# Selective scan with a top-k expert layer: a cast and its transfers placed later, and one wide bias product

## The diff under test

The cast to `bc_mid` of the next sequence moves on ScalarE from between the GELUs of the second quarter to behind the decays made in it. GpSimd makes `bc_lo` in the third quarter, after its second state, instead of at the end of the second. The three transfers into `bcs`, all queued in the second quarter before, go out in the second, third and fourth. The bias of the expert's second layer (`b2`) was one product of 256 columns for each of the two sequences of a unit; now one product of 512 columns, with the bias row read twice, starts the whole bank.

```diff
--- before.py
+++ after.py
@@ -327,15 +327,21 @@
             for part in range(4):
                 residual(part)
 
-            def move_parts(nb, par, used):
+            def move_high(nb, par, used):
 
                 held(all_done, nb)
                 sp.dma_start(c_rows[nb - 1], bc_all[BC - N:BC, :]).then_inc(c_out, 16)
                 held(hi_done, nb)
                 held(b_ready, used)
                 sp.dma_start(bcs[0:32, par], bc_hi[64:96, :]).then_inc(hi_moved, 16)
+
+            def move_mid(nb, par):
+
                 held(mid_done, nb)
                 sp.dma_start(bcs[32:64, par], bc_mid[64:96, :]).then_inc(mid_moved, 16)
+
+            def move_low(nb, par):
+
                 held(lo_done, nb)
                 sp.dma_start(bcs[64:96, par], bc_lo[64:96, :]).then_inc(lo_moved, 16)
 
@@ -347,7 +353,9 @@
                 sp.dma_start(c_all[:, u % 2], c_rows[u // SLOTS:u // SLOTS + 1, first:first + STEPS, :]
                              .broadcast_to([P, STEPS, T])).then_inc(c_in[u % 2], 16)
 
-            move_parts(1, 0, 0)
+            move_high(1, 0, 0)
+            move_mid(1, 0)
+            move_low(1, 0)
             load_c(0)
             for part in range(4, HALF // UB):
                 residual(part)
@@ -361,7 +369,11 @@
                     if there(u + 1, NU):
                         load_c(u + 1)
                     if sl == 1 and there(b + 1, NB):
-                        move_parts(b + 2, (m + 1) % 2, b * N)
+                        move_high(b + 2, (m + 1) % 2, b * N)
+                    if sl == 2 and there(b + 1, NB):
+                        move_mid(b + 2, (m + 1) % 2)
+                    if sl == 3 and there(b + 1, NB):
+                        move_low(b + 2, (m + 1) % 2)
                     if sl != 0:
                         continue
                     if there(b + 2, NB):
@@ -485,7 +497,7 @@
                             take_du(b + 2, (m + 1) % 2, (j * 2 + (m + 1) // 2 + 1) * 16)
                         if sl == 1 and i == 0 and there(b, NB) and there(b + 1, NB):
                             take_rest(b + 2)
-                        if sl == 1 and i == 3 and there(b, NB) and there(b + 1, NB):
+                        if sl == 2 and i == 1 and there(b, NB) and there(b + 1, NB):
                             take_lo(b + 2)
                         if i == 0:
                             if there(u + 2, NU):
@@ -676,8 +688,6 @@
                             take_yrow(0, b * 2 - 1, b * 16 - 16)
                         if pair == 1 and sl == 3 and there(b, NB) and there(b + 1, NB):
                             skip_term((m + 1) % 2, (j * 2 + (m + 1) // 2 + 1) * 16, b * N + 1)
-                        if pair == 1 and sl == 1 and there(b, NB) and there(b + 1, NB):
-                            take_mid(b + 2)
                         if pair == 2 and there(u + 1, NU):
                             take_ext(k + 1, u + 2, u * 4)
                     if sl == 2 and there(b, NB) and there(b + 1, NB):
@@ -694,6 +704,7 @@
                         if sl == 0:
                             take_bc(b + 2)
                         if sl == 1:
+                            take_mid(b + 2)
                             take_z(b + 2, (m + 1) % 2, 0)
                     if sl == 3 and there(b - 1, NB):
                         take_yrow(1, b * 2, b * 16 - 16)
@@ -1089,11 +1100,14 @@
                                     pe.wait_ge(w2_in[e2], j * 16 + 16)
                             c = (q - 4) // 2
                             o = bank_l[k % 2][:, c * D:(c + 1) * D]
-                            if q % 2 == 0:
-                                nc.tensor.matmul(o, ones3[:], b2_all[:, expert_of(u - 1) * D:expert_of(u - 1) * D + D], start=True, stop=False)
+                            if q == 4:
+                                e = expert_of(u - 1)
+                                nc.tensor.matmul(bank_l[k % 2][:].rearrange("p (c d) -> p c d", c=UB), ones3[:],
+                                                 b2_all[:, e * D:e * D + D][:, None, :].broadcast_to([3, UB, D]),
+                                                 start=True, stop=False)
                             for f in range(4 * (q % 2), 4 * (q % 2) + 4):
                                 i = nc.tensor.matmul(o, hid[:, (k - 1) % 2, f, c * K:(c + 1) * K], w2_sb[:, le2, f],
-                                                     start=False, stop=(f == FC - 1))
+                                                     start=False, stop=(f == FC - 1 and c == UB - 1))
                             if q == 7:
                                 i.then_inc(down_done, 1)
                         if q == LATE:
```

## The computation

```python
# scan: x here is the normalised input
deltaBC = x @ W_deltaBC.T
delta, Bmat, Cmat = jnp.split(deltaBC, [64, 80], axis=-1)
delta = softplus(delta @ W_dt.T + b_dt)
deltaA = jnp.exp(delta[..., None] * A)
BX = delta[..., None] * Bmat[:, :, None, :] * x[..., None]
_, hs = jax.lax.associative_scan(_combine, (deltaA, BX), axis=1)
y = jnp.einsum('blds,bls->bld', hs, Cmat) + D * x
...
# experts: b = 32 sequences, E = 8, K = 128 tokens each, F = 1024
G, I = jax.lax.top_k(Sm, K)
ex = jnp.take_along_axis(x[:, None, :, :], I[..., None], axis=2)
h1 = gelu(jnp.einsum('bekh,ehf->bekf', ex, W1) + b1[None, :, None, :])
out = jnp.einsum('bekf,efh->bekh', h1, W2) + b2[None, :, None, :]
new_x = zeros.at[..., I].add(G[..., None] * out)
```

## Baseline

| | before |
|---|---|
| time, median of 3 | 2570.74 us (2570.37 to 2574.43) |
| profiled execution: its time, its span | 2570.78 us, 2569.1 us |
| VectorE busy | 2429.4 us (95%) |
| TensorE busy (weight loads apart) | 2362.7 us (92%) |
| GpSimd busy | 2200.3 us (86%) |
| ScalarE busy | 1958.2 us (76%) |
| granted TensorE clock, mean of the span | 0.973 |

### Profiler output for the unedited kernel

How to read it: one execution, slowest core, us unless ns; L and a number is a source line. 1 busy time by engine, 2 the same in 40 slices (tenths; PEclk the granted TensorE clock), 3 DMA queues, 4 the chain that set the end, 5 groups by cost and what they waited for, 6 DMA issues and landing times. The chain is left out here.

```text
span 2569.1 us, 32727 instructions
## 1 busy us (share of the span) xinstructions
PE 2362.7 (92%) x10412; PEld 1776.6 (69%) x10412; DVE 2429.4 (95%) x2092; ACT 1958.2 (76%) x3436; POOL 2200.3 (86%) x1258
## 2 busy tenths in 40 slices
PE   6747999999989999999999999999999999999996
PEld 2315777777767777777777777777777777777775
DVE  5599999999989999999999999999999999999995
ACT  6646787878777878787778788777777878777783
POOL 4325999989989999999999899899988899999996
PEclk9968999999999999999999999999999999999998
DMA  9983455344544444444444444444445344354343
GB/s 338 366 309 122 130 169 143 108 125 98 136 99 136 105 135 101 124 109 110 133 113 129 111 110 125 100 131 116 129 96 144 99 119 121 93 148 99 88 103 54
DMA packets 143768, 342.10 MB, mean 133 GB/s; under 512 B 16784, under 2 KB 101872, under 8 KB 126960
## 3 DMA queue, kind: packets, MB, share of 16 engines
q1 hardware_dynamic: 71728, 239.11, 26.3%
q0 software_dynamic: 70656, 100.70, 21.6%
q10 hardware_dynamic: 1216, 0.23, 0.0%
HBM read 251.89 MB, written 101.71 MB: 138 GB/s over the span
## 5 line engine op out<-in xcount | busy, mean ns | idle before, releaser
L481 POOL TENSOR_TENSOR ysum<-ysum,prod 128x1024 f32<-128x1024 f32 x480 | 1297.8, 2704 | 96.9 <-DVE prod L898 93.7
L889 DVE TENSOR_TENSOR_SCAN bank_x<-decay,bank_x 128x1024 f32<-128x1024 f32 x512 | 1169.8, 2285 | 0.0
L1079 PE MATMUL bank_l<-ext,w_sb 128*128 128x256 f32 x4096 | 965.1, 382 | 29.4 <-ACT og L668 19.6
L1095 PE MATMUL bank_l<-w_sb,hid 128*128 128x256 f32 x4096 | 991.2, 393 | 0.0
L1079 PEld LDWEIGHTS bank_l<-ext,w_sb 128*128 128x128 f32 x4096 | 758.8, 191 | 191.5 <-ACT og L668 32.4
L1095 PEld LDWEIGHTS bank_l<-w_sb,hid 128*128 128x128 f32 x4096 | 767.5, 193 | 162.4 <-issue 38.8
L832 DVE TENSOR_TENSOR bank_x<-du,bank_b 128x1024 f32<-128x1024 f32 x512 | 617.8, 1207 | 55.2 <-PE bank_b L994 55.2
L625 ACT ACTIVATE hid<-bank_l,b_all 128x256 f32<-128x256 f32 x1024 | 430.6, 475 | 295.5 <-PE bank_l L1079 294.9
L616 ACT ACTIVATE decay<-delta,a_sb 128x511 f32<-128x511 f32 x1024 | 640.0, 707 | 1.2
L898 DVE TENSOR_TENSOR prod<-bank_x,c_all 128x1024 f32<-128x1024 f32 x512 | 621.8, 1214 | 0.1
L500 POOL DMA_INDIRECT out<-og,idx_all x256 | 409.3, 1599 | 49.1 <-POOL ysum L481 37.3
(11 more groups left out here) (94 smaller groups left out, 1646.5 us busy)
## 6 DMA issues: line engine op xcount, KB each, us to landing
c_all<-c_rows SPq DMA_DIRECT2D x128, 1024.0 KB, 5.4
w_sb<-in_w SPq DMA_DIRECT2D x32, 1024.0 KB, 8.9
decay<-in_x SPq DMA_DIRECT2D x32, 512.0 KB, 6.5
xn_rows<-decay POOLq DMA_DIRECT2D x32, 512.0 KB, 5.9
xn_cols<-delta SPq DMA_DIRECT2D x32, 512.0 KB, 5.5
xnt<-xn_cols SPq DMA_DIRECT2D x32, 512.0 KB, 6.7
out<-yrow POOLq DMA_DIRECT2D x32, 512.0 KB, 7.1
ex<-xn_rows,idx_all POOLq DMA_INDIRECT x256, 2.8
```

What stands on the lines that cost most here:

```text
L481: nc.gpsimd.tensor_tensor(ysum[:, m % 2], first, prod[:, i], ALU.add).then_inc(sum_done, 1)
L889: nc.vector.tensor_tensor_scan(bank_x[:, s % 2], decay[:, k % 2, i].rearrange("p c t -> p (c t)"), bank_x[:, s % 2], 0.0, ALU.mult, ALU.ad ...
L1079: i = nc.tensor.matmul(bank_l[(q + k) % 2][:, (f % 2) * UT:(f % 2 + 1) * UT], w1_sb[:, e2, hc, f * P:(f + 1) * P], ext[:, k % 2, hc], star ...
L1095: i = nc.tensor.matmul(o, hid[:, (k - 1) % 2, f, c * K:(c + 1) * K], w2_sb[:, le2, f], start=False, stop=(f == FC - 1))
```

## Measured

Run time went down by 2.5%.

| | before | after |
|---|---|---|
| time, median of 4 | 2570.61 us (2570.37 to 2574.43) | 2508.59 us (2505.83 to 2510.19) |
| ratio, with its 95% interval | | 0.9754 (0.9737 to 0.9771) |
| profiled span | 2569.1 us | 2504.1 us |
| VectorE busy | 95% | 97% |
| TensorE busy | 92% | 94% |

What follows compares the result with a forecast made beforehand. Vector was taken to bound the steady part. 2570.74 us less 55.2 us of its waits for bank_b gave 2515.5 us; 8.5 us for waits that stay made 2524 us, range 2514 to 2548 us.

Steps and rivals of the forecast that it cites:

- the cast's stall goes and Vector gains: Scalar's cast to bc_mid, moved behind the decays, no longer waits for bc_rest; Vector's 55.2 us of waits go.
- The floor of 2515.5 us: Kernel time without Vector's waits for TensorE's spread of B into bank_b: 2570.74 - 55.2 = 2515.5 us.
- 6 to 12 us of Vector's waits would stay: Vector's waits expected to remain in the quarters where TensorE also projects and expands: 6 to 12 us.
- 31 batches of about 1.8 us: One stall per batch, ahead of the down projection's bias, was taken to make up Vector's 55.2 us of waits.
- the wide bias matters because TensorE is close behind: One 512-column bias product saves 13 us of TensorE over 128 units, adding to its slack of about 38 us.
- the 0.1 us per unit: Estimated TensorE saving from one bias product of 512 columns in place of two of 256.
- the later bc_lo and transfers cost nothing: bc_lo and two later transfers keep most of a quarter before the next batch's first spread; no new wait counted.
- The danger that the cast would hold up the z evictions: Cast ahead of z evictions delays TensorE's second expansion; 2.0 us per batch beyond the gain means near 2580 us; slower 0.04.

## Review

### Why the direction was right and the size was not

**The main cause.** ScalarE applies GELU to the expert's up projections in four pairs. Its cast to bc_mid stood between the second and third pair and waited for GpSimd's bc_rest, 127.5 us in 32 casts. The third pair was late, and TensorE's down projection writes the bank that this pair reads, so TensorE stood 62.6 us for GELUs in front of its bias product. Vector, which bounds the loop, then waited for TensorE's spread of B into bank_b. With the cast alone put behind the decays, the bias, bc_lo and the transfers all as before, the kernel took 2509.81 us against 2574.44 us for the kernel before in the same comparison (ratio 0.9743; the whole change has 0.9754), and the loop from Vector's first scan to its last took 2268.6 us, the same as with the whole change. That the place of the wait matters and not the wait itself: with the cast only one pair of GELUs later, Scalar still waited 70.1 us for bc_rest, and the kernel took 2513.91 us.

**That the cast's stall goes and Vector gains: right.** The prediction read the chain from the idle time of the cast, of TensorE in front of the bias, and of Vector. Vector's waits for bank_b went from 55.2 us to none.

**The floor of 2515.5 us: wrong, by about 7 us.** The prediction subtracted the 55.2 us that the profile records as Vector's idle time. The recorded idle time starts at the recorded end of the scan, but an undisturbed product starts about 0.1 us before that end. By start to start the 70 waits cost 61.9 us. 2570.6 - 61.9 is 2508.7 us, and 2508.59 us was measured; that the two agree to 0.1 us is in part luck, as the runs of the changed kernel spread from 2505.83 to 2510.19 us.

**That 6 to 12 us of Vector's waits would stay, because TensorE is close behind and also projects and expands: wrong.** None stayed, not even with the two narrow bias products in the otherwise changed kernel (2508.71 us, with no wait of Vector for bank_b). The waits of Vector in the quarter behind the stall, 0.77 and 0.36 us in one batch, looked like that quarter's own load. They were the tail of the stall: TensorE came out of it late, and its next two spreads were 5.33 and 4.92 us apart where Vector's undisturbed step takes 4.44 us. With the narrow products and no stall these spreads are as far apart (5.34 and 4.92 us), but TensorE enters them with lead enough, and its shortest lead in the loop is 0.98 us.

**How the two misses add up.** The forecast of 2524 us was 15.4 us too high: some 6.7 us from the floor and 8.5 us from the waits that were to stay. Had only the floor been off, the time would have come out at 2517.3 us, and had only the waits been off, at 2515.5 us, both inside the range of 2514 to 2548 us. The two together put it outside.

**What one stall costs: the prediction named only the idle time, and took one size for all.** It spread the 55.2 us over 31 batches of about 1.8 us, though the batch that it showed has 2.6 us of waits. There are two kinds. In 12 places of the loop before, the granted clock stood at 0.50 (1.2 GHz) behind the idle time, and the same 16 products took 5.41 us, in the batch shown, instead of 3.72. A usual stall of TensorE of about 1.9 us cost Vector 2.9 us with the clock down (10 of them) and 1.2 us at full clock (17); the difference is 17 us of the gain. Two more places at half clock lie behind two longer stalls. The changed kernel has no such stretch past the loop's start. The Trainium skill, "TensorE: Matmul & The Clock Gate", section "HAM oscillation — how this bites in real kernels", tells of a kernel in which TensorE waits between its bursts and starts the next one throttled each time. The trace agrees in part: the clock fell behind 12 of 29 such waits and not each time, and in the batch shown PEclk was still 1.00 through the wait, then 0.76 and 0.50 over the work behind it.

**That the wide bias matters because TensorE is close behind: the saving was right, its worth was not.** The wide product takes 0.31 us from its start to that of the next product, the two narrow ones took 0.42, and the difference is the 0.1 us per unit that the prediction estimated. With the cast moved it is worth nothing: without it the ratio to the kernel before is 0.9741, with it 0.9754, and the loop takes 2268.6 us either way. With the cast in its old place, which the prediction did not consider, it made the kernel 1.44% slower (2612.86 us against 2574.44): TensorE came earlier to the stall, idled 2.50 us in place of 1.88, and ran at half clock in 26 stretches instead of 12. The same wide product issued twice brought the time back to that of before (ratio 0.9991), and the narrow ones issued twice made the kernel 0.4% faster than before (2560.82 us against 2571.37), with 2 stretches at half clock.

**That the later bc_lo and transfers cost nothing: right.** With the cast alone moved, and bc_lo and the transfers in their old places, the loop is as long, so they bring nothing either. The danger that the cast would hold up the z evictions did not come: in the changed kernel TensorE waits for them once, for 2.0 us, ahead of the loop. With the cast among the GELUs, but one pair later, it waited for them 25 times for about 0.6 us without any cost to Vector, and for 3.7 and 2.7 us in the two batches in which bc_rest was late; these two are what Vector lost there.

**What stays open.** Of two stalls of 1.86 and 1.88 us in the same kernel, one was followed by a stretch at half clock and the other was not, and the wide bias issued twice has a longer idle time than the kernel before (2.05 us) with fewer such stretches (10). So the idle time's length alone does not decide it. The falls are not scattered, though: in the kernel before, nine of the ten come behind the bias products at 818.5, 1037.1 and 1255.7 us, at 1402.0, 1620.6 and 1839.2 us, and at 1989.1, 2207.7 and 2426.3 us, in each group every third batch, 218.6 us apart. When the idle time comes seems to count beside how long it is; no run here was made to show it.

### What to carry to other kernels

When one engine's small instruction waits for another, look at what stands behind it in program order: here 0.6 us of cast held the GELUs, the GELUs held TensorE, and TensorE held the engine that bounds the loop. A cast that is needed much later goes behind the work that others wait for. To size such a gain, measure starts against the starts of an undisturbed step, not the recorded idle time. Look for half clock behind each idle stretch of TensorE, and don't take waits shortly after a stall for a separate cause. A saving on an engine just before a stall mostly lengthens the stall, and here it cost time through the clock.

### What the runs showed of the hardware that was not expected

- With TensorE stalled once per batch, less TensorE work (the bias as one product of 512 columns in place of two of 256) made the kernel slower by 1.44%, and more (the narrow products issued twice) made it faster by 0.4%. Where the clock held, the order was the usual one (0.9 us lost per batch against 1.3 us), so it is the granted clock that turns it: 16 fp32 products of 256 columns took 3.72 us at full clock, 5.41 us with a part at half, and 6.58 us with nearly all at half.
- Behind idle times of TensorE of about 1.9 us its granted clock fell in 10 places of one run, and behind 17 others of the same length it held.
- In the kernel before, Vector's instructions start 0.08 to 0.10 us ahead of the recorded end of the one before, so each wait costs that much more than it records: the 70 waits for bank_b, 55.2 us as recorded, cost 61.9 us.
- This overlap is not fixed. With the cast alone moved, Vector's loop has no wait, and the recorded duration of the same scan grows from 2.28 to 2.74 us through it, while the next product starts 2.19 us behind the scan all along. With the cast one pair of GELUs later there are two waits, and behind each the scan's recorded duration is back at about 2.29 us. Those two waits are recorded as 7.9 us and cost 8.4 us. The profile's count of Vector's busy time then rises without any work being added: the product with bank_b counts 617.8 us before and 634.4 us after. Why it grows is not shown.
